# A convolution tile from 32 loaded rows and two copies, its turns one pair late; norm moments and norms taken into the stage ahead

### What is the reference?

```python
x = x + 0.5 * _L0_ffn_ref(_layernorm(x), ...)        # low-rank FFN
x = x + _L0_attn_ref(_layernorm(x), qk, ov)          # one wide causal head
x = x + 0.5 * _L0_ffn_ref(_layernorm(x), ...)
x = x + 0.5 * _L1_ffn_ref(_layernorm(x), ...)        # 8 experts, top 2
x = x + _L1_attn_ref(_layernorm(x), a, b, c)         # the convolution
x = x + 0.5 * _L1_ffn_ref(_layernorm(x), ...)
...
def _L1_attn_ref(u, a, b, c):      # u: 1 x 2048 x 128
    ut = swapaxes(u, 1, 2)
    k = companion_kernel(a, b, c, Lq)          # 32 kernels of 2048 taps
    k_full = repeat(k, nh, axis=0)             # each for 4 channels
    y = fft_conv(ut, k_full)                   # causal convolution over time
    return swapaxes(y, 1, 2)
```

### Which lines change?

A Toeplitz tile is loaded with 32 rows (2048 + 96 columns) instead of 64 (2048 + 64). A first copy makes rows 32 to 63, a second rows 64 to 127. VectorE makes both for even kernels and the first one of every second odd kernel; ScalarE makes the rest. The tiles of the ring lie elsewhere in the arena, and the loads of kernels 3, 4 and 5 wait for the third chunk of the expert FFN ahead rather than for its end. TensorE turns the sums of a group after the first pair of the next group, and VectorE adds them one group later. `Norm` gets two switches, and a stage can make a norm for the next one (`next`): the expert FFNs take its moments behind each chunk, with root and scaling left to the stage behind; `ProjectOut` makes the moments, the root and the scaling. What takes a `next`: the convolution, the quantised FFNs and `Prepare`. The second argument given to an expert FFN says whether the norm behind it is transposed. The diff is whole but for the lines that pass arguments and defaults.

```diff
@@ -60,8 +60,8 @@
 LATE_AT, LATE_N = columns(LATE)
 ARENA = 24576
 EXPERTS = E * 2 * H1 + 2 * E * P
-TOEP = T + P // 2
-RING, EARLY_TOEP = 8, 3
+TOEP = T + 3 * P // 4
+RING, EARLY_TOEP, AHEAD_TOEP = 8, 3, 3
 TW = 2 * H1 + P + 1
 
 
@@ -270,8 +270,10 @@
 class Norm:
 
 
-    def __init__(self, chip, turns=True):
+
+    def __init__(self, chip, turns=True, moments=True, scales=True):
         self.c, self.turns, sig = chip, turns, chip.sig
+        self.takes_moments, self.scales = moments, scales
         self.seen = sig.claim("tile_seen", NT)
         self.moments = sig.claim("tile_moments", NT)
         self.root = sig.claim("deviation_rooted", NC)
@@ -300,9 +302,9 @@
 
     def vector(self, e):
         for k in range(NC + 1):
-            if k < NC:
+            if k < NC and self.takes_moments:
                 self.moments_of(e, k)
-            if k:
+            if k and self.scales:
                 self.scale(e, k - 1)
 
     def rooted(self, e, k):
@@ -317,7 +319,7 @@
 
     def scalar(self, e):
         for k in range(NC + 1):
-            if k < NC:
+            if k < NC and self.scales:
                 self.rooted(e, k)
             if k and self.turns:
                 self.keep(e, k - 1)
@@ -876,8 +878,8 @@
 
 
 def load_toeplitz(e, c, h, tile, marks):
-    src = bass.AP(tensor=c.k_dram.tensor, offset=h * (P + T) + 1, ap=[[1, P // 2], [1, TOEP]])
-    e.dma_start(tile[0:P // 2, :], src).then_inc(marks.sem, 16)
+    src = bass.AP(tensor=c.k_dram.tensor, offset=h * (P + T) + 1, ap=[[1, P // 4], [1, TOEP]])
+    e.dma_start(tile[0:P // 4, :], src).then_inc(marks.sem, 16)
 
 
 class Route:
@@ -1018,6 +1020,7 @@
                              2 * E, self.HT, [chip.tail[:, 0:CH], chip.tail[:, CH:2 * CH]])
         self.down = sig.claim("expert_down", 2 * NT)
         self.added = sig.claim("expert_added", E * NT)
+        self.next = Norm(chip, turns=turns, moments=False)
         self.ends = [self.added[-1], self.down[-1], self.hidden.acted[-1]]
 
     def tensor(self, e):
@@ -1097,6 +1100,8 @@
                     e.scalar_tensor_tensor(c.X[:, i, :], c.bank(4 + g % 4)[:, (ex % 4) * P:(ex % 4 + 1) * P],
                                            c.prob[:, i, ex:ex + 1], c.X[:, i, :], ALU.mult,
                                            ALU.add).then_inc(self.added.sem, 1)
+            e.wait_ge(*self.added[E * TPC * k - 1])
+            self.next.moments_of(e, k - 1)
 
     def scalar(self, e):
         self.fence(e)
@@ -1116,21 +1121,28 @@
         sig = chip.sig
         self.early = early
         at = EXPERTS
-        self.U, at = chip.take(at, NK, 2 * NT * CPK)
+        self.toep = [toep_early(chip, h) for h in range(EARLY_TOEP)]
+        for k in range(AHEAD_TOEP):
+            tile, at = chip.take(at, TOEP)
+            self.toep.append(tile)
         self.ys = [None, None]
         for k in range(2):
             self.ys[k], at = chip.take(at, CH)
-        self.toep = [toep_early(chip, h) for h in range(EARLY_TOEP)]
-        for k in range(RING - EARLY_TOEP):
+        for k in range(RING - EARLY_TOEP - AHEAD_TOEP):
             tile, at = chip.take(at, TOEP)
             self.toep.append(tile)
+        self.U, at = chip.take(at, NK, 2 * NT * CPK)
+        self.chunks_down = before.down
         self.ring = [sig.dma(f"toeplitz_in{k}", NK // RING - (k < EARLY_TOEP)) for k in range(RING)]
-        self.norm = Norm(chip, turns=False)
+        self.norm = before.next or Norm(chip, turns=False)
         self.cleared = sig.claim("signal_padded", 1)
         self.flipped = sig.claim("signal_flipped", NC)
         self.spread = sig.claim("signal_spread", NC)
-        self.shifted_v = sig.claim("toeplitz_shifted_vector", NK // 2)
-        self.shifted_s = sig.claim("toeplitz_shifted_scalar", NK // 2)
+        self.place_v = self.place((h, half) for q in range(0, NK, 2) for h, half in ((q, 0), (q + 1, 0), (q, 1))
+                                  if not self.by_scalar(h, half))
+        self.place_s = self.place((h, half) for h in range(1, NK, 2) for half in range(2) if self.by_scalar(h, half))
+        self.shifted_v = sig.claim("toeplitz_shifted_vector", len(self.place_v))
+        self.shifted_s = sig.claim("toeplitz_shifted_scalar", len(self.place_s))
         self.summed = sig.claim("kernel_summed", NK)
         self.y_copied = sig.claim("signal_copied", 4)
         self.y_turned = sig.claim("signal_turned", 4)
@@ -1142,12 +1154,22 @@
             return self.early[-1]
         return self.ring[h % RING][h // RING - (h % RING < EARLY_TOEP)]
 
-    def shifted(self, h):
-        return self.shifted_s[h // 2] if h % 2 else self.shifted_v[h // 2]
+    def by_scalar(self, h, half):
+
+        return h % 2 == 1 and (half == 1 or h % 4 == 3)
+
+    def place(self, copies):
+        return {copy: n for n, copy in enumerate(copies)}
+
+    def shifted(self, h, half=1):
+
+        return self.shifted_s[self.place_s[h, half]] if self.by_scalar(h, half) else self.shifted_v[self.place_v[h, half]]
 
     def sync(self, e):
-        self.fence(e)
+        e.wait_ge(*self.chunks_down[2 * TPC * (NC - 1) - 1])
         for h in range(EARLY_TOEP, NK):
+            if h == EARLY_TOEP + AHEAD_TOEP:
+                self.fence(e)
             if h >= RING:
                 e.wait_ge(*self.summed[h - RING])
             load_toeplitz(e, self.c, h, self.toep[h % RING], self.ring[h % RING])
@@ -1176,20 +1198,38 @@
                 for h in after[pair]:
                     if h % 2 == 0:
                         self.shift_vector(e, h)
-            xs = c.X[:, :, 32 * b:32 * b + 32].rearrange("p i (g c) -> p g i c", c=CPK)
-            e.wait_ge(*self.y_turned[b])
-            e.tensor_tensor(xs, c.bank(4 + b).rearrange("p (g i c) -> p g i c", g=8, i=NT), xs,
-                            ALU.add).then_inc(self.added.sem, 1)
+            if b:
+                self.add(e, b - 1)
+        self.add(e, 3)
+
+    def add(self, e, b):
+        c = self.c
+        xs = c.X[:, :, 32 * b:32 * b + 32].rearrange("p i (g c) -> p g i c", c=CPK)
+        e.wait_ge(*self.y_turned[b])
+        e.tensor_tensor(xs, c.bank(4 + b).rearrange("p (g i c) -> p g i c", g=8, i=NT), xs,
+                        ALU.add).then_inc(self.added.sem, 1)
 
     def shift_vector(self, e, h):
+        self.quarter_vector(e, h)
+        if not self.by_scalar(h + 1, 0):
+            self.quarter_vector(e, h + 1)
         tile = self.toep[h % RING]
+        e.wait_ge(*self.shifted(h, 0))
+        e.tensor_copy(tile[P // 2:P, 0:T], tile[0:P // 2, P // 2:P // 2 + T]).then_inc(self.shifted_v.sem, 1)
+
+    def quarter_vector(self, e, h):
+        tile, n = self.toep[h % RING], T + P // 2
         e.wait_ge(*self.loaded(h))
-        e.tensor_copy(tile[P // 2:P, 0:T], tile[0:P // 2, P // 2:TOEP]).then_inc(self.shifted_v.sem, 1)
+        e.tensor_copy(tile[P // 4:P // 2, 0:n], tile[0:P // 4, P // 4:P // 4 + n]).then_inc(self.shifted_v.sem, 1)
 
     def shift_scalar(self, e, h):
-        tile = self.toep[h % RING]
-        e.wait_ge(*self.loaded(h))
-        e.activation(tile[P // 2:P, 0:T], tile[0:P // 2, P // 2:TOEP], ACT.Copy).then_inc(self.shifted_s.sem, 1)
+        tile, n = self.toep[h % RING], T + P // 2
+        if self.by_scalar(h, 0):
+            e.wait_ge(*self.loaded(h))
+            e.activation(tile[P // 4:P // 2, 0:n], tile[0:P // 4, P // 4:P // 4 + n],
+                         ACT.Copy).then_inc(self.shifted_s.sem, 1)
+        e.wait_ge(*self.shifted(h, 0))
+        e.activation(tile[P // 2:P, 0:T], tile[0:P // 2, P // 2:P // 2 + T], ACT.Copy).then_inc(self.shifted_s.sem, 1)
 
     def scalar(self, e):
         c, after = self.c, self.order()
@@ -1218,6 +1258,8 @@
         e.wait_ge(*self.cleared[0])
         for b in range(4):
             for pair in range(4 * b, 4 * b + 4):
+                if b and pair == 4 * b + 1:
+                    self.turn(e, b - 1)
                 for k in range(2):
                     e.wait_ge(*self.shifted(2 * pair + k))
                     e.wait_ge(*self.loaded(2 * pair + k))
@@ -1230,10 +1272,14 @@
                                        stop=delta == NT - 1)
                         if delta == NT - 1:
                             ins.then_inc(self.summed.sem, 1)
-            e.wait_ge(*self.y_copied[b])
-            for q in range(4):
-                ins = e.transpose(c.bank(4 + b)[:, q * P:(q + 1) * P], self.ys[b % 2][:, q * P:(q + 1) * P], c.IDF[:, :])
-            ins.then_inc(self.y_turned.sem, 1)
+        self.turn(e, 3)
+
+    def turn(self, e, b):
+        c = self.c
+        e.wait_ge(*self.y_copied[b])
+        for q in range(4):
+            ins = e.transpose(c.bank(4 + b)[:, q * P:(q + 1) * P], self.ys[b % 2][:, q * P:(q + 1) * P], c.IDF[:, :])
+        ins.then_inc(self.y_turned.sem, 1)
 
 
 class QuantisedFFN(Stage):
@@ -1251,9 +1297,9 @@
             si[k], at = chip.take(at, CH)
         self.HT = HT
         self.loaded = sig.dma("quantised_weights_in")
-        self.norm = Norm(chip)
```

(30 more changed lines are left out.)

### What did one profiled run look like?

How to read it: one execution, slowest core, us unless ns; L and a number is a source line. 1 busy time by engine, 2 the same in 40 slices (tenths; PEclk the granted TensorE clock), 3 DMA queues, 4 the chain that set the end, 5 groups by cost and what they waited for, 6 DMA issues and landing times.

```text
span 3872.1 us, 72517 instructions
## 1 busy us (share of the span) xinstructions
PE 3519.6 (91%) x29391; PEld 1438.6 (37%) x29391; DVE 3015.4 (78%) x6543; ACT 2320.7 (60%) x2736; POOL 155.9 (4%) x417
## 2 busy tenths in 40 slices
PE   5989889889999997899999979689997999999988
PEld 3756666622222223322222246322224122222254
DVE  5255535589999984699999946788984999999557
ACT  2222232228888885288888862247785388888832
POOL 0000000020000000100000000200001000000000
PEclk8889989969999998699999989779998699999989
DMA  0010430040000000400000000300002200000000
GB/s 29 1 53 1 88 76 1 12 115 21 2 2 2 2 2 11 120 2 2 2 2 2 2 23 1 99 23 2 2 2 55 67 2 2 2 2 2 2 22 11
DMA packets 33140, 84.46 MB, mean 22 GB/s; under 512 B 10370, under 2 KB 25542, under 8 KB 26406
## 3 DMA queue, kind: packets, MB, share of 16 engines
q1 hardware_dynamic: 32662, 78.16, 7.5%
q10 hardware_dynamic: 144, 1.66, 0.1%
HBM read 65.06 MB, written 14.73 MB: 21 GB/s over the span
## 4 chain that ended last, share of the span: by engine, by line
DVE 50%; PE 41%; ACT 3%; issue 2%; SPq 2%; DMA 1%; POOL 1%; ACTq 0%; DVEq 0%
DVE pm L2051 43%; PE ps L1985 6%; PE ps L1943 5%; PE ps L964 4%; PE ps L967 3%; PE ps L1043 3%; PE ps L2260 3%; PE ps L2281 2%; PE ps L1966 2%; SPq L1360 1%; ACT arena L2009 1%; PE ps L1227 1%; PE ps L763 1%; DVE XN L298 1%; PE ps L1982 1%
## 5 line engine op out<-in xcount | busy, mean ns | idle before, releaser
L2051 DVE TENSOR_REDUCE pm<-ps 128x1 f32<-128x512 f32 x3456 | 2109.4, 683 | 95.1 <-PE ps L1943 89.6
L2009 ACT ACTIVATE arena<-ps 128x1024 f32<-128x1024 f32 (+1 forms) x1856 | 1855.9, 1002 | 437.7 <-PE ps L1966 309.6
L1943 PE MATMUL ps<-arena 64*128 64x512 bf16 (+1 forms) x3712 | 1304.1, 399 | 56.8 <-DMA arena<-parts_dram 43.8
L1985 PE MATMUL ps<-arena,VA 128*16 128x256 f32 (+1 forms) x13824 | 1079.7, 384 | 29.1 <-ACT EV L2030 24.1
L1966 PE MATMUL ps<-arena 64*128 64x512 bf16 (+1 forms) x3520 | 1017.3, 379 | 8.5 <-DMA arena<-m_dram 7.8
L1943 PEld LDWEIGHTS ps<-arena 64*128 64x128 bf16 x3712 | 329.1, 93 | 1112.7 <-DVE pm L2051 861.7
L1985 PEld LDWEIGHTS ps<-arena,VA 128*16 128x16 f32 x13824 | 228.0, 94 | 506.4 <-ACT arena L2009 400.8
L1966 PEld LDWEIGHTS ps<-arena 64*128 64x128 bf16 x3520 | 186.6, 94 | 63.3 <-issue 49.3
L983 ACT ACTIVATE EV<-ps 128x512 f32<-128x512 f32 x128 | 76.3, 598 | 203.6 <-PE ps L964 203.6
L995 DVE TENSOR_TENSOR arena<-EV,ps 128x512 f32<-128x512 f32 x128 | 87.9, 687 | 125.4 <-PE ps L967 120.8
L964 PE MATMUL ps<-XNT,arena 128*128 128x512 f32 x304 | 161.8, 615 | 2.3 <-DVE arena L1279 1.5
(11 more groups left out here) (276 smaller groups left out, 2806.1 us busy)
## 6 DMA issues: line engine op xcount, KB each, us to landing
arena<-parts_dram SPq DMA_DIRECT2D x192, 128.0 KB, 2.9
parts_dram<-parts SPq DMA_DIRECT2D x32, 384.0 KB, 2.9
arena<-k_dram SPq DMA_DIRECT2D x20, 528.0 KB, 11.0
arena<-in_pad SPq DMA_DIRECT2D x16, 512.0 KB, 7.9
parts<-k_dram SPq DMA_DIRECT2D x8, 528.0 KB, 6.4
arena<-in_w SPq DMA_DIRECT2D x4, 1024.0 KB, 5.9
VA<-k_dram SPq DMA_DIRECT2D x4, 528.0 KB, 7.1
arena<-in_w12T SPq DMA_DIRECT2D x1, 2048.0 KB, 13.2
```

Of the source, the lines that this page charges most:

```text
L1943: ins = e.matmul(bank[:, 0:w], QR[half(par), q, 2 * g + pp, qt * P:(qt + 1) * P], KT[half(par), kc, 2 * g + pp, 0:w], start=True, stop=True)
L1985: ins = e.matmul(c.bank(4)[32 * hh:32 * hh + VW, a:b], c.VA[:, j, GH * g + hh, :], self.PB[:, (first + hh) % self.PBS, a:b], start=j == 0 ...
L2009: e.activation(self.PB[:, s:s + 2, offs[0]:CH], c.bank(t % 4, 2).rearrange("p (a t) -> p a t", a=2)[:, :, offs[0]:CH], ACT.Exp, scale=self ...
L2051: e.tensor_reduce(top, bank, AX, ALU.max).then_inc(self.emptied_v.sem, 1)
```

### How long did it take before?

| | |
|---|---|
| median of 3 runs | 3872.43 us (3870.66 to 3880.73) |
| profiled execution, its own time | 3873.87 us |
| its span | 3872.1 us |
| TensorE (PE) busy | 3519.6 us, 91% |
| VectorE (DVE) busy | 3015.4 us, 78% |
| ScalarE (ACT) busy | 2320.7 us, 60% |
| GpSimd (POOL) busy | 155.9 us, 4% |
| first and last product of the convolution | 449.6 and 533.5 us |
| loads of a Toeplitz tile | 528.0 KB, median 9.4 us from issue to landing |
| VectorE's copy of 64 rows by 2048 | 1.22 us |
| ScalarE's copy of the same | 1.91 us |

### What did the forecast say?

The convolution's loads were taken as the limit, with TensorE the limit after the change. Savings of 14 + 3 + 5 - 2.5, about 19.5 us, gave 3853 us, range 3844 to 3864.

### Did it help?

The edit saved 0.76% of the run time.

The changed kernel takes 3844.56 us (median of 4 runs, 3843.74 to 3849.03), the kernel before 3875.08 us beside it (3870.66 to 3880.73). The ratio is 0.9924, with a 95% interval of 0.9912 to 0.9936. The profiled execution took 3843.74 us, its span is 3841.9 us.

The account below looks back on a forecast made before the run.

Parts of the forecast that it names:

- the largest gain: Convolution: stage of some 68 us where it took 84, start about 1.5 us later, net about 14 us saved.
- What held the convolution: Convolution: loads are the limit, DMA engines 0.98 busy; halving their bytes makes the stage TensorE's.
- The added copies: Convolution: extra copies fit; for four kernels VectorE about 6.2 us, ScalarE 5.8 us, TensorE 8.2 us.
- What the late turn is worth: Convolution: TensorE begins the next group before it turns the last; no size of its own given.
- The term that was mis-sized: Convolution: eight kernels need 16.35 us of TensorE; four such groups and the turns make some 68 us.
- The start of the convolution: Convolution: starts about 1.5 us later, two quarter copies before VectorE's first half copy; moments' saving behind first expert FFN counted here.
- The norms: About 3 us saved behind the second expert FFN, 5 us after the first projection out.
- The loss: After the second projection out: temper weights made only after the last scaling, about 2.5 us lost.
- The rival: Convolution: loads no sooner, two dependent copies lengthen refills, 8 to 10 us more, 3876 us; chance of slower 0.03.

### Why was the prediction right, and one term too large?

The forecast was 3853 us, 19.5 us less than the kernel before; 3844.56 us were measured, 30.5 less. The mechanism was right; the size of the largest gain was not, and the time lies only 0.6 us inside the fast end of the range of 3844 to 3864 us. Of the 30.5 us, 23.7 are the convolution's products. "The products" means here the stretch from the convolution's first product to its last add.

**What held the convolution.** The forecast said that the loads were the limit and that halving their bytes would leave the stage to TensorE. That is shown. Before, the DMA engines were 0.98 busy at 204 GB/s while TensorE worked 16.31 of 21.50 us; after, TensorE is busy for 60.14 of 60.30 us and the DMA engines for 0.41 of the time. The added copies fit, as forecast: VectorE is busy for 46.9 and ScalarE for 46.0 of the 60.3 us. With 64 rows loaded and everything else of the change kept, the kernel took 3855.6 us, 11.0 more than the changed one, and its products 79.9 us instead of 62.3. The main cause of the measured gain is this: half the bytes per tile, 17.7 us of the products by this run alone (79.9 to 62.3), and 16.8 with the turn at its old place (85.9 to 69.1, where the early loads and the place of the tiles changed too). The Trainium skill, SBUF — State Buffer, section "Door 1: The DMA port swizzle", says that partitions 0 to 63 reach the same 8 ports as 0 to 31, and lists 196 and 189 GB/s for them in transfers of 1 MiB. This case agrees that fewer rows give up no bandwidth, at higher figures: 64 rows came at 189 to 217 GB/s with the engines full, and three tiles of 32 rows, loaded while the expert FFN still ran, at 232 (the changed kernel; the last three columns are granted clock, DMA share and GB/s):

```profile
core 0: us, PE busy (x) PEld busy (x) DVE busy (x) ACT busy (x) POOL busy (x), PEclk, DMA share, GB/s
423.00:426.00 3.00, 3.00 (x29) 3.00 (x28) 2.77 (x13) 0.00 (x0) 0.00 (x0) 1.00 1.00 232
```

A 268 KB tile landed in 4.1 us (median of all) where a 528 KB one took 9.4.

**What the late turn is worth.** It was in the same sum. With each turn put back right behind its group in the changed kernel, the time is 3853.85 us and the products take 69.1 us, 6.8 more; alone in the kernel before, the late turn brought 5.6 us, and its products fell by 6.6 (85.9 to 79.4). So 6.6 to 6.8 us of the 23.7 are its own, with 64 rows as with 32.

**The term that was mis-sized.** Eight kernels were priced at 16.35 us, read from the last group of the kernel before, and the stage at "some 68 us". They take 14.12 us, and the stage from first to last product 60.2. The 16.35 us held products at half clock. In the kernel before, each of the three waits at a turn was followed by some microseconds in which the granted clock was at 1.2 GHz, the lower of its two levels. Busy time by stretch, the kernel before (length, each engine's busy time and count, then the granted clock as a share of 2.4 GHz, DMA share and GB/s):

```profile
465.00:468.00 3.00, 0.50 (x10) 0.26 (x6) 1.22 (x1) 0.06 (x1) 0.00 (x0) 1.00 0.98 203
468.00:471.00 3.00, 0.48 (x2) 0.48 (x3) 0.00 (x0) 2.44 (x2) 0.00 (x0) 0.90 1.02 208
471.00:474.00 3.00, 3.00 (x27) 2.67 (x28) 1.91 (x2) 0.04 (x1) 0.00 (x0) 0.53 1.00 203
...
492.00:495.00 3.00, 2.43 (x18) 2.10 (x20) 1.24 (x2) 0.52 (x1) 0.00 (x0) 0.50 1.06 214
495.00:498.00 3.00, 3.00 (x34) 3.00 (x32) 0.67 (x1) 1.91 (x1) 0.00 (x0) 0.55 0.95 192
498.00:501.00 3.00, 3.00 (x60) 3.00 (x58) 1.22 (x1) 0.97 (x1) 0.00 (x0) 1.00 0.27 53
...
516.00:519.00 3.00, 2.96 (x22) 2.63 (x24) 1.77 (x2) 0.40 (x1) 0.00 (x0) 0.50 1.03 208
```

Three busy microseconds hold 60 products at full clock and 27 to 34 where it is near half. That is where most of the 66.79 us of TensorE's busy time came from: the same products take 60.14 us now, and with the turn put back, where the three waits are of 2.2 us and the clock stays full, 60.35. The Trainium skill, TensorE: Matmul & The Clock Gate, Part 1, says that the gate has two states only, 1.2 and 2.4 GHz, and that readings between them are not a third; the rows above agree as far as they go: long stretches show 1.00 or 0.50, and what lies between stands next to a change from one to the other. With 14.12 us a group the stage is 7.8 us shorter than the forecast's 68, and that is most of the 11 us by which the forecast gain fell short.

**The start of the convolution.** The forecast had it 1.5 us later. Counted from the end of the expert FFN ahead, whose own end moves between executions, it came 0.3 us sooner. With 64 rows loaded and the rest of the change kept, the same stretch took 10.85 us, where it was 13.96 before and 13.67 after: so what stands ahead of the first product became 3.1 us shorter with the norm's moments taken in the stage before, and 2.8 us longer again with the quarter copies. The direction of each part was right, their difference was not, by 1.8 us.

**The norms.** Behind the second expert FFN 3 us were forecast and 3.6 came. Behind the first projection out 5 were forecast and 4.9 came. Both are read from the traces of before and after; no run takes these two parts back by themselves. The scaling behind the first projection out no longer meets GpSimd's work on the table, which starts at 1480.6 us, after the last scaling: each of the 16 scalings takes 0.34 to 0.35 us, where four of them together had taken 4.34. What the next stage waits for now is the last scaling, at 1479.45 us, and, 0.03 us behind it, the load of the weights, 3.63 us from the fence, which the forecast had not in its sum. The Trainium skill, SBUF — State Buffer, section "SBUF: two separate sides", says that GpSimd and VectorE's two-port operations lock each other out for a whole instruction. The traces go with it: a scaling of 128 x 128 takes up to 2.04 us beside an instruction of GpSimd, and 0.35 us at most without one.

**The loss.** Behind the second projection out 2.5 us of loss were forecast, since the temper weights, which the next stage's first product needs, are made only after the last scaling. The wide projection comes 3.1 us later (17.7 us behind the first add, where it was 14.6), and the first reduction of the heads 2.9 us later (51.8 against 48.9). With the norm of that stage alone put back where it was, the kernel took 3839.93 us, 4.6 less than the changed one; the wide projection came at 14.6 us again and the first reduction at 49.6.

**The other side.** The rival was that two dependent copies would lengthen every refill and make the kernel slower. With the late turn they don't: a refill has three pairs of TensorE's work to hide in, and TensorE waits for no tile once the products run. With each turn right behind its group they did, since ScalarE's order puts them ahead of the copy of the sums, and TensorE waited 2.2 us at each of three turns; even so that kernel, at 3853.85 us, was faster than the one before.

### What carries over to other kernels?

Where a tile can be grown from fewer loaded rows by copies on engines with time to spare, the bytes saved are worth more than the copies cost as long as the DMA engines are the full ones; read that from the stretch, not from the mean over the kernel. A price read from a stretch with waits in it holds TensorE's lower clock too: take the count of products per busy microsecond from a stretch without waits before it goes into a sum. An engine's program order is a chain of its own: a short copy that others wait for belongs ahead of long ones that nobody needs yet, or its reader belongs later. And a norm moved ahead of a fence takes with it all that stood behind it: what the next stage makes first should be made before the fence (no run here tried that), or the norm left where it was.

### What did the runs show of the hardware?

- A copy of 32 rows costs as much as one of 64: VectorE 1.25 us for 32 x 2112 and 1.22 us for 64 x 2048, ScalarE 1.96 and 1.91 us.
- In the kernel before, TensorE's three waits of 5.0 to 6.3 us were each followed by a granted clock near 0.50. The three waits of 2.2 us in the kernel with the turn put back left it at 1.00, and so did thirteen of up to 2.1 us in the kernel before with the late turn alone. In the kernel with 64 rows it fell once, to 0.69 and 0.74 in two stretches of 3 us from 510 us on, with no wait over 1.8 us; why it fell there stays open.
- Loads of 528 KB into 64 rows ran at 189 to 217 GB/s with the DMA engines full, and loads of 268 KB into 32 rows at 232. A 268 KB tile took 4.1 us from issue to landing at the median and 3.3 at least, a 528 KB tile of the kernel before 9.4 and 5.1.
- A scaling of 128 x 128 on VectorE takes 0.34 us alone, and up to 2.04 us beside a GpSimd instruction on 96 rows of 897.
